# First attention: where the exponentials of a block's first eight heads are made

## The chip, the cores and the metric

The kernel runs on one core of a Trainium2 chip. The metric is the device time of one execution in microseconds (us): 2570.55 us, the median of three executions (2569.45 to 2571.15). TensorE (PE in the rows; PEld is its weight load) multiplies matrices, VectorE (DVE), ScalarE (ACT) and GpSimd (POOL) do elementwise work, and SyncE (SP) issues transfers. Each engine works through its own queue in order and waits there on semaphores.

## The reference

Four layers, each of them a gated attention followed by a gated feed-forward part, are applied to x of 32 blocks with 128 tokens and 128 channels. The change concerns only the attention of the first layer:

```python
def _L0_xattn_ref(q_tokens, kv_tokens, Wq, Wk, Wv, Wo):
    q = q_tokens @ Wq.T
    k = kv_tokens @ Wk.T
    v = kv_tokens @ Wv.T
    ...                                  # 16 heads of 8 channels
    scale = 1.0 / jnp.sqrt(jnp.asarray(DK, q.dtype))
    attn = jnp.einsum('bhqd,bhkd->bhqk', q, k) * scale
    attn = jax.nn.softmax(attn, axis=-1)
    out = jnp.einsum('bhqk,bhkd->bhqd', attn, v)
    out = out.transpose(0, 2, 1, 3).reshape(B, T_q, Q_DIM)
    return out @ Wo.T

x = x + jnp.tanh(g_xattn[0]) * _L0_xattn_ref(_layernorm(x, axis=-1), ctx_768, ...)
```

The softmax of a row needs its maximum subtracted before the exponential, or given to it: exp(scale * s - scale * max).

## The kernel before

`attention16` serves the first attention (`affine` false, tag L0) and the second (`affine` true, tag L1); the change touches only the paths of the first. Its work is cut into 32 blocks of 128 tokens and each block into two steps of eight heads, so 64 steps, in four turns of 16 (`units = 2 * BODY`, `BODY = 8`). In this text a step whose number s in its turn is even holds the first eight heads of its block, an odd one the second eight. The order on each engine is written out by hand and is a software pipeline: in step s the engines work on different older steps.

**TensorE** (L623 on). In an even step: the scores of the whole block (`scores`, L588: four matmuls into the banks `S[:, 0]` of the first eight heads and `S[:, 1]` of the second eight), which wait for `shifted` of the step before. Then, in each step, the transposes of the probabilities of step s - 3 (`flip`, L598, two halves of four heads, into the two banks of `T`), in odd steps with the projections of a later block between the halves (L577 to L579), in even steps the output projection (L637) after them, and at last `weigh` of step s - 4 (L610 and L614: values and row sums, into `O`), which counts up `weighed`. In steps 3 and 11 four transposes of the normalised x (L561) come first.

**The two banks of T.** The slots of `T` go round in the order in which they are filled. So in an odd step the second half of `flip` waits until ScalarE has copied the first half out (`kept`, the place two back).

**VectorE.** In each step `shift`: the row maxima of eight heads (L434, a reduction of 128x1024 scores in PSUM to `mx`), then the subtraction of the maxima (L436, PSUM to `pr` in SBUF), which counts up `shifted`. In odd steps there follow `residual` (L444) and `divide` of an older block: the reciprocal of the row sums (L413), which waits for `weighed` of step s - 4, that is for the last `weigh` of the same step s on TensorE, and two multiplications (L418). In steps 0 and 8 come the statistics of the layer norm of a group of four blocks (L127 to L132), in steps 1 and 9, behind `divide`, its normalisation (L144 to L157).

**ScalarE.** In step s: the exponential of step s - 2 (L527, 128x1024 in place in `pr`, counts up `exped`), in steps 3 and 11 the copy of the transposed x (`keep_x`, L498), the copy of the first half of the turned probabilities of step s - 3 (`keep_turned`, L517), in odd steps the copies of a projection (`keep_projections`, L508 and L509; they too wait for `weighed` of step s - 4), and the copy of the second half (L517).

**GpSimd** spreads the keys of a block (L351) and takes the roots of the norm (L137). SP only loads contexts and weights here.

Of the kernel before, what the change touches and what calls it, by code (L numbers as in the profile page):

```python
# [15 lines left out]
ALU = mybir.AluOpType  # L16
# [195 lines left out]


def attention16(nc, C, tag, W, wqT, wkT, wvT, woT, tg, affine, background=(), background_landed=None):

# [48 lines left out]
    def due(m, first):  # L266
        return (m >= 0 or not first) and m < units

    with ExitStack() as ctx:
# [120 lines left out]
        @block.vector  # L390
        def _(v):
            for x in (N.var_ready, st_ready, normed, added):
                v.sem_inc(x, CREDIT)
            for x in (clipped, maxed) if affine else (shifted,):
                v.sem_inc(x, CREDIT)
            vec = Steps(own)
            if affine:
                nc.vector.tensor_scalar(rec[:, :], C.ones, W["L1_bv"], None, ALU.mult).then_inc(bo_done, 1)

            def statistics(i, u):  # L400
                N.statistics(nc, vec, lambda k: C.Xt[:, bass.ds(i, 1), GRP * u + k, :], u)

            def normalise(i, u, turned):
                N.affine(nc, v, vec, i, u)
                if turned is not None:
                    v.wait_ge(filled, done(turned))
                for k in range(GRP):
                    ins = N.apply(nc, st[:, u, k, :], C.Xt[:, bass.ds(i, 1), GRP * u + k, :], u, k)
                ins.then_inc(st_ready, 1)

            def divide(i, b):
                v.wait_ge(weighed, done(units * i + 2 * b + 1))
                nc.vector.reciprocal(rec[:, :], O[:, P:2 * P]).then_inc(vec.done, vec.one())  # L413
                v.wait_ge(out_done, done(BODY * i + b - 2))
                nc.vector.wait_ge(vec.done, vec.count)
                for g in range(2):
                    mine, other = slice(64 * g, 64 * g + 64), slice(64 - 64 * g, 128 - 64 * g)
                    ins = nc.vector.tensor_tensor(oT[mine, b % 2, :], O[mine, 0:P], rec[other, :], ALU.mult)  # L418
                ins.then_inc(normed, 1)

            def shift(i, s, turned):
                n = units * i + s

                if turned is not None:
                    v.wait_ge(filled, done(turned))
                v.wait_ge(scored, done(n))
                bank = S[:, s % 2, :, :].rearrange("p a (j t) -> p (a j) t", j=4)
                x = pr[:, s % 4, :, :]
                if affine:
                    nc.vector.tensor_scalar(x, bank, CLAMP / scale, -CLAMP / scale, ALU.min, ALU.max).then_inc(clipped, 1)  # L430
                    v.wait_ge(clipped, done(n))
                    nc.vector.tensor_reduce(mx[:, s % 4, :], x, AX.X, ALU.max).then_inc(maxed, 1)  # L432
                else:
                    nc.vector.tensor_reduce(mx[:, s % 4, :], bank, AX.X, ALU.max).then_inc(vec.done, vec.one())  # L434
                    nc.vector.wait_ge(vec.done, vec.count)
                    nc.vector.tensor_tensor(x, bank, mx[:, s % 4, :].unsqueeze(2).to_broadcast([P, 8, P]),  # L436
                                            ALU.subtract).then_inc(shifted, 1)

            def residual(i, b):
                v.wait_ge(out_done, done(BODY * i + b))  # L440
                if affine:
                    v.wait_ge(biased, done(BODY * i + b))
                x = C.Xt[:, bass.ds(i, 1), b, :]
                nc.vector.scalar_tensor_tensor(out=x, in0=outp, scalar=tg, in1=x, op0=ALU.mult,  # L444
                                               op1=ALU.add).then_inc(added, 1)

            def of_block(i, b):
                return (i, b) if b >= 0 else (i - 1, b + BODY)

            def turn(i, first, last):  # L450
                for s in range(units + (lo + 4 if last else 0)):
                    if s < units:
                        t, m, l = turning(i, s - 4, last)
                        shift(i, s, None if first and s < 4 else place(t, ("t", m, 1), l))
                    if (s - lo) % 2 == 1 and due(s - lo - 2, first):
                        residual(*of_block(i, (s - lo - 3) // 2))
                    if (s - lo) % 2 == 1 and due(s - lo, first):
                        divide(*of_block(i, (s - lo - 1) // 2))
                    if s == 0:
                        statistics(i, 1)  # L460
                    if s == 1:
                        normalise(i, 1, None if first else place(i - 1, ("x", 1)))
                    if not last:
                        if s == 8:
                            statistics(i + 1, 0)
                        if s == 9:
                            normalise(i + 1, 0, 0 if first else place(i - 1, ("x", 2)))
                v.wait_ge(vec.done, vec.count)
                v.sem_clear(vec.done)
                vec.restart()  # L470

            statistics(0, 0)
            normalise(0, 0, None)
            v.wait_ge(once, 2)
            if affine:
                v.wait_ge(bo_ready, 1)
                bo = C.rows["L1_bo"]
                nc.vector.tensor_tensor(bo, bo, outp, ALU.add).then_inc(bo_added, 1)
                v.wait_ge(bo_added, 1)
                nc.vector.tensor_scalar(bo, bo, tg, None, ALU.mult).then_inc(bo_added, 1)  # L480
            v.wait_ge(vec.done, vec.count)
            v.sem_clear(vec.done)
            vec.restart()
            turn(0, True, False)
            with v.Fori(1, TURNS - 1) as i:
                turn(i, False, False)
            turn(TURNS - 1, False, True)
            v.wait_ge(added, done(NB - 1))

        @block.scalar  # L490
        def _(act):
# [21 lines left out]
            def keep_turned(i, key, last, n):  # L513
                act.wait_ge(weighed, done(n - 2))
                act.wait_ge(filled, done(place(i, key, last)))
                _, m, half = key
                nc.scalar.activation(pT[:, m % 2, 4 * half:4 * half + 4, :],  # L517
                                     T[:, slot(i, key, last), :].rearrange("p (j t) -> p j t", j=4),
                                     ACT.Identity).then_inc(kept, 1)

            def turn(i, first, last):
                for s in range(units + (lt if last else 0)):
                    n = units * i + s
                    if due(s - le, first):
                        act.wait_ge(shifted, done(n - le))
                        x = pr[:, (s - le) % 4, :, :]
                        nc.scalar.activation(x, x, ACT.Exp, scale=scale).then_inc(exped, 1)  # L527
                    if s in X_AT and not (last and X_AT[s] == 2):
                        keep_x(i, ("x", X_AT[s]), last)
                    t, m, l = turning(i, s - lt, last)  # L530
                    if due(s - lt, first):
                        keep_turned(t, ("t", m, 0), l, n - lt)
                    made = projecting(i, s, first, last)
                    if made:
                        keep_projections(*made, made[1][1], BODY * i + (s + 3) // 2)
                    if due(s - lt, first):
                        keep_turned(t, ("t", m, 1), l, n - lt)

            keep_x(None, ("x", 0))
            for b in range(2):  # L540
# [7 lines left out]
        def _(pe):  # L548
# [32 lines left out]
            def scores(i, b, first, last):  # L581
                pe.wait_ge(kept, done(place(*prepared(i, b, first, last))))
                pe.wait_ge(spread, done(BODY * i + b))
                pe.wait_ge(emptied, done(units * i + 2 * b - 1))
                for g in range(2):
                    for p in range(2):
                        rows = slice(64 * g + 32 * p, 64 * g + 32 * p + 32)
                        ins = nc.tensor.matmul(S[:, g, p, :], qk[rows, b % 2, 0, :], kx[rows, b % 2, :, :],  # L588
                                               start=True, stop=True)
                    ins.then_inc(scored, 1)  # L590
# [3156 lines left out]
```

## Time and profile before

| what | value |
|---|---|
| median of three executions | 2570.55 us |
| profiled execution, own time | 2569.32 us |
| its span | 2567.6 us |
| mean granted TensorE clock | 0.871 of full speed |
| busy over the whole span: PE, DVE, ACT, POOL | 82%, 66%, 46%, 39% |
| first attention | about 20 to 275 us of the span |
| in it, from 60 to 260 us: PE, DVE, ACT, POOL busy | 177.1, 192.0, 125.3 and 31.0 us of 200 |

The rows on which the prediction rests stand in a section of their own further down. In a timeline row the first number is the start in microseconds from the start of the span, the second the duration (of the whole group where the row ends in xN), and what stands in square brackets is how long the engine sat idle before it and who released it. Durations of neighbouring rows overlap a little, since an instruction starts while the one before it is still draining; for the length of a chain one therefore takes the distance from start to start. The shares over the whole span mix a dozen stages; only the stage around the change counts here.

### The profile page before, as it was taken

To read this page: it belongs to the slowest core of one execution; us is meant where nothing else is said; L and a number is where in the kernel's file an instruction comes from. 1 tells how busy PE (TensorE), PEld (TensorE's weight loads), DVE (VectorE), ACT (ScalarE), POOL (GpSimd) and SP (SyncE) were. 2 spreads that over 40 slices of the span, in tenths; PEclk is the share of its full clock that TensorE was granted. 3 is DMA by queue.
4 is the path that set the end of the run, shared out by engine and by line. 5 is a ranking of instruction groups with operands and counts; after the bars stand their busy time and mean duration, and the time that the engine had idled before them with its cause. 6 is when DMAs were issued, how large, how long until landed. Compare 5 with 4: busy or idle time off the path is not lost. (4 is left out here: it accounts for less than half of the span.)

```text
span 2567.6 us, 48394 instructions
## 1 busy us (share of the span) xinstructions
PE 2117.3 (82%) x16587; PEld 1581.7 (62%) x16587; DVE 1688.8 (66%) x5161; ACT 1180.5 (46%) x2392; POOL 1004.0 (39%) x1262
## 2 busy tenths in 40 slices
PE   5888666995688979995999999979968887887595
PEld 3666546995465646663788788846634444665574
DVE  6999632444799967763666566556569888048563
ACT  3666214663466632220555555546636555134242
POOL 1111073332566738870333333320036655115233
PEclk9999687997799989995999999989967777569698
DMA  7000511114100000002000000000000000410213
GB/s 265 8 10 2 84 50 48 47 47 145 43 8 7 2 1 1 1 3 39 5 6 5 5 6 6 3 1 1 1 10 11 15 12 9 120 41 9 66 49 122
DMA packets 67307, 84.24 MB, mean 33 GB/s; under 512 B 9307, under 2 KB 54973, under 8 KB 66085
## 3 DMA queue, kind: packets, MB, share of 16 engines
q1 hardware_dynamic: 61480, 70.79, 9.4%
q0 software_dynamic: 5632, 10.94, 1.4%
q8 instruction: 113, 1.85, 0.3%
q14 instruction: 82, 0.66, 0.1%
HBM read 55.61 MB, written 26.79 MB: 32 GB/s over the span
## 5 line engine op out<-in xcount | busy, mean ns | idle before, releaser
L1636 POOL TENSOR_TENSOR L_pr<-L_pr,L_rc 128x992 f32<-128x992 f32 (+1 forms) x128 | 130.7, 1042 | 315.1 <-DVE L_rc L1690 315.1
L1675 DVE TENSOR_REDUCE L_mx<-L_S 128x8 f32<-128x992 f32 (+1 forms) x128 | 82.4, 685 | 147.5 <-PE L_S L1836 147.5
L517 ACT ACTIVATE L_pT<-L_T 128x512 f32<-128x512 f32 x256 | 146.7, 603 | 44.6 <-PE L_T L598 42.5
L598 PE MATMUL L_T<-sec_const,L_pr 128*128 128x128 f32 x1024 | 158.5, 291 | 2.1 <-ACT L_pT L517 0.2
L598 PEld LDWEIGHTS L_T<-sec_const,L_pr 128*128 128x128 f32 x1024 | 116.4, 146 | 67.8 <-issue 35.0
L358 POOL TENSOR_TENSOR L_pr<-L_pr,L_mx 128x1024 f32<-128x1024 f32 x64 | 121.4, 1896 | 81.6 <-DVE L_mx L432 81.4
L527 ACT ACTIVATE L_pr<-L_pr 128x1024 f32<-128x1024 f32 x128 | 137.0, 1071 | 12.0 <-POOL L_pr L358 8.9
L1213 DVE TENSOR_TENSOR L0f_hT<-L0f_sg,L0f_U 128x512 f32<-128x512 f32 x72 | 49.5, 688 | 138.3 <-ACT L0f_sg L1287 138.3
L610 PE MATMUL L_O<-L_pT,L_V 128*32 128x128 f32 x2048 | 139.9, 280 | 0.0
L614 PE MATMUL L_O<-L_pT,L_units 128*32 128x128 f32 x2048 | 139.9, 280 | 0.0
L351 POOL TENSOR_TENSOR L_kx<-L_qk,sec_const 128x512 f32<-128x512 f32 x64 | 66.5, 1040 | 176.9 <-ACT L_V L509 176.7
L1074 POOL DMA_INDIRECT tile_out<-L0f_yg,L0f_idx x72 | 70.9, 985 | 139.5 <-DVE L0f_yg L1223 134.3
L2211 PE MATMUL L2f_H<-sec_f,L2f_xnT 128*128 128x512 f32 x256 | 118.0, 604 | 0.0
L870 ACT ACTIVATE L1f_sg<-L1f_G 128x512 f32<-128x512 f32 x80 | 47.5, 597 | 152.1 <-PE L1f_U L894 152.0
L610 PEld LDWEIGHTS L_O<-L_pT,L_V 128*32 128x32 f32 x2048 | 104.8, 112 | 19.6 <-issue 11.8
L588 PE MATMUL L_S<-L_kx,L_qk 32*128 32x512 f32 x512 | 77.9, 677 | 41.0 <-DVE L_pr L436 24.0
L2173 ACT ACTIVATE L2f_r<-L2f_H,L2f_wt 128x512 f32<-128x512 f32 x128 | 87.9, 687 | 45.8 <-PE L2f_H L2211 39.5
L614 PEld LDWEIGHTS L_O<-L_pT,L_units 128*32 128x32 f32 x2048 | 104.7, 112 | 0.0
L2624 PEld LDWEIGHTS L_tb<-L_D,L_E 128*128 128x128 f32 x256 | 52.3, 298 | 83.0 <-issue 83.0
L2624 PE MATMUL L_tb<-L_D,L_E 128*128 128x128 f32 x256 | 57.7, 398 | 54.1 <-POOL L_D L2351 53.7
L904 PEld LDWEIGHTS L1f_Y<-sec_f,L1f_aT 128*128 128x128 f32 x640 | 82.0, 192 | 32.1 <-issue 31.3
L2433 DVE MATCH_REPLACE8 L_Wk<-L_more,L_Wk 128x128 f32<-128x128 f32 x384 | 101.5, 275 | 0.0
(574 smaller groups left out, 6219.0 us busy)
## 6 DMA issues: line engine op xcount, KB each, us to landing
conv_Tz<-kpad SPq DMA_DIRECT2D x8, 1024.0 KB, 6.9
sec_f<-in_sec_f SPq DMA_DIRECT2D x1, 6692.0 KB, 21.0
L_ctxT<-in_ctxT SPq DMA_DIRECT2D x32, 192.0 KB, 2.5
tile_in<-L0f_blank SPq DMA_DIRECT2D x1, 5200.0 KB, 32.4
L0f_xg<-tile_in SPq DMA_DIRECT2D x80, 65.0 KB, 1.9
sec_f<-in_sec_f SPq DMA_DIRECT2D x1, 4630.0 KB, 14.2
xnT<-tile_out SPq DMA_DIRECT2D x8, 512.0 KB, 7.1
xn<-tile_out SPq DMA_DIRECT2D x8, 512.0 KB, 7.7
```

Of the source, the lines that this page charges most:

```text
L358: nc.gpsimd.tensor_tensor(x, x, mx[:, s % 4, :].unsqueeze(2).to_broadcast([P, 8, P]), ALU.subtract).then_inc(shifted, 1)
L517: nc.scalar.activation(pT[:, m % 2, 4 * half:4 * half + 4, :], T[:, slot(i, key, last), :].rearrange("p (j t) -> p j t", j=4), ACT.Identit ...
L527: nc.scalar.activation(x, x, ACT.Exp, scale=scale).then_inc(exped, 1)
L598: ins = nc.tensor.transpose(T[:, slot(i, ("t", m, half), last), j * P:(j + 1) * P], pr[:, m % 4, 4 * p + h, :], C.ident)
L610: nc.tensor.matmul(O[32 * c:32 * c + 32, 0:P], V[:, b % RINGV, 4 * c + h, :], pT[:, m % 2, 2 * h + p, :], start=(h == 0), stop=(h == 3))
L614: ins = nc.tensor.matmul(O[32 * c:32 * c + 32, P:2 * P], units4[:, h, :], pT[:, m % 2, 2 * h + p, :], start=(h == 0), stop=(h == 3))
L1636: ins = nc.gpsimd.tensor_tensor(pr[:, s % 4, :, cols], pr[:, s % 4, :, cols], rc[:, s % 2, j, :].unsqueeze(2).to_broadcast([P, 8, w]), ALU ...
L1675: nc.vector.tensor_reduce(mx[:, s % 2, j, :], S8[:, :, cols], AX.X, ALU.max).then_inc(vec.done, vec.one())
L2173: nc.scalar.activation(r[:, s % 2, e, :], H[:, e, :], ACT.Relu, scale=wt[:, i % 2, j, e:e + 1]).then_inc(relued, 1)
L2211: nc.tensor.matmul(H[:, e, :], F.xnT[:, (2 * i + u) % RING, k * P:(k + 1) * P], We[:, 512 * e:512 * e + 512], start=True, stop=True).then_ ...
L2433: nc.vector.match_replace(wk[:, h, :], best[:, h, :], src[:, h, :], TAKEN).then_inc(vec.done, vec.one())
L2624: ins = nc.tensor.matmul(tb[:, 0:P], E[:, n % 2, h, :], D[:, n % 2, h, :], start=(h == 0), stop=(h == H3 - 1))
```

## The change

In the first attention, for even steps only:

- VectorE no longer subtracts. It multiplies the eight maxima (128x8) by -scale in place, and this small instruction counts up `shifted`.
- ScalarE makes the exponentials of an even step with eight instructions of one head each (128x128), straight from the banks of `S[:, 0]` to `pr`, with the negated maximum as bias. They stand at the end of ScalarE's step s itself and not at the start of step s + 2.
- The exponential of an odd step stays one instruction over `pr`, and stands now at the start of the next (even) step, no longer one step later.
- TensorE's `scores` also wait for `exped` of the block before, since ScalarE now reads `S[:, 0]`.

```diff
@@ def shift @@
                     nc.vector.tensor_reduce(mx[:, s % 4, :], bank, AX.X, ALU.max).then_inc(vec.done, vec.one())
                     nc.vector.wait_ge(vec.done, vec.count)
-                    nc.vector.tensor_tensor(x, bank, mx[:, s % 4, :].unsqueeze(2).to_broadcast([P, 8, P]),
-                                            ALU.subtract).then_inc(shifted, 1)
+                    if s % 2 == 0:
+                        nc.vector.tensor_scalar(mx[:, s % 4, :], mx[:, s % 4, :], -scale, None, ALU.mult).then_inc(shifted, 1)
+                    else:
+                        nc.vector.tensor_tensor(x, bank, mx[:, s % 4, :].unsqueeze(2).to_broadcast([P, 8, P]),
+                                                ALU.subtract).then_inc(shifted, 1)
@@ ScalarE, def turn @@
-                    if due(s - le, first):
+                    if affine and due(s - le, first):
                         act.wait_ge(shifted, done(n - le))
                         x = pr[:, (s - le) % 4, :, :]
+                        nc.scalar.activation(x, x, ACT.Exp, scale=scale).then_inc(exped, 1)
+                    if not affine and s % 2 == 0 and due(s - 1, first):
+                        act.wait_ge(shifted, done(n - 1))
+                        x = pr[:, (s - 1) % 4, :, :]
                         nc.scalar.activation(x, x, ACT.Exp, scale=scale).then_inc(exped, 1)
...
                     if due(s - lt, first):
                         keep_turned(t, ("t", m, 1), l, n - lt)
+                    if not affine and s % 2 == 0 and s < units:
+                        act.wait_ge(shifted, done(n))
+                        for j in range(8):
+                            ins = nc.scalar.activation(pr[:, s % 4, j, :], S[:, 0, j // 4, j % 4 * P:j % 4 * P + P], ACT.Exp,
+                                                       bias=mx[:, s % 4, j:j + 1], scale=scale)
+                        ins.then_inc(exped, 1)
@@ TensorE, def scores @@
                 pe.wait_ge(emptied, done(units * i + 2 * b - 1))
+                if not affine:
+                    pe.wait_ge(exped, done(units * i + 2 * b - 2))
```

ScalarE's queue over one block in the first turn, from the odd step's first copy on, as it stood before (`L_pT<-L_T` are the copies of a turned half, `L_qk` and `L_V` those of a projection, `L_pr<-L_pr` the exponentials over eight heads; in brackets the semaphores waited for):

```order
L517 ACTIVATE L_pT<-L_T 128x512 [waits L0_filled,L0_weighed]
L508 ACTIVATE L_qk<-L_T 128x256 [waits L0_weighed,L0_filled]
L509 ACTIVATE L_V<-L_T 128x4x4x8
L517 ACTIVATE L_pT<-L_T 128x512 [waits L0_filled,L0_weighed]
L527 ACTIVATE L_pr<-L_pr 128x1024 [waits L0_shifted]
L517 ACTIVATE L_pT<-L_T 128x512 [waits L0_filled,L0_weighed] x2
L527 ACTIVATE L_pr<-L_pr 128x1024 [waits L0_shifted]
```

And the same stretch now, beginning with the exponentials of the even step ahead of it (`L_pr<-L_S,L_mx`, one and seven of one head each):

```order
L550 ACTIVATE L_pr<-L_S,L_mx 128x128 [waits L0_shifted]
L550 ACTIVATE L_pr<-L_S,L_mx 128x128 x7
L522 ACTIVATE L_pT<-L_T 128x512 [waits L0_filled,L0_weighed]
L513 ACTIVATE L_qk<-L_T 128x256 [waits L0_weighed,L0_filled]
L514 ACTIVATE L_V<-L_T 128x4x4x8
L522 ACTIVATE L_pT<-L_T 128x512 [waits L0_filled,L0_weighed]
L536 ACTIVATE L_pr<-L_pr 128x1024 [waits L0_shifted]
L522 ACTIVATE L_pT<-L_T 128x512 [waits L0_filled,L0_weighed] x2
```

Both kinds of exponential stand where a large one stood before the first copy of the odd step, but what they wait for differs: the one before was that of the odd step two back, the eight now are those of the even step just begun.

VectorE's queue over one block of the same turn before:

```order
L434 TENSOR_REDUCE L_mx<-L_S 128x8 [waits L0_scored,L0_filled]
L436 TENSOR_TENSOR L_pr<-L_S,L_mx 128x1024 [waits L0_own]
L434 TENSOR_REDUCE L_mx<-L_S 128x8 [waits L0_scored,L0_filled]
L436 TENSOR_TENSOR L_pr<-L_S,L_mx 128x1024 [waits L0_own]
L444 SCALAR_TENSOR_TENSOR X<-L_outb,tgs,X 128x128 [waits L0_out_done]
L413 RECIPROCAL L_rec<-L_O 128x128 [waits L0_weighed]
L418 TENSOR_TENSOR L_oT<-L_O,L_rec 64x128 [waits L0_own,L0_out_done]
```

And now:

```order
L436 TENSOR_REDUCE L_mx<-L_S 128x8 [waits L0_scored,L0_filled]
L439 TENSOR_SCALAR L_mx<-L_mx 128x8 [waits L0_own]
L436 TENSOR_REDUCE L_mx<-L_S 128x8 [waits L0_scored,L0_filled]
L441 TENSOR_TENSOR L_pr<-L_S,L_mx 128x1024 [waits L0_own]
L449 SCALAR_TENSOR_TENSOR X<-L_outb,tgs,X 128x128 [waits L0_out_done]
L415 RECIPROCAL L_rec<-L_O 128x128 [waits L0_weighed]
L420 TENSOR_TENSOR L_oT<-L_O,L_rec 64x128 [waits L0_own,L0_out_done]
```

Only the first subtraction of the block has given way to the small multiplication; the rest of the order stands as it was.

## Rows read from the trace of the kernel before

**Rows 1.** The head of the page: span and instructions.

```profile
span 2567.6 us, 48394 instructions
```

**Rows 2.** PE, PEld, DVE, ACT, POOL busy from 60 to 260 us; PEclk, DMA share, GB/s.

```profile
60.00:260.00 200.00, 177.11 (x2584) 130.44 (x2581) 192.00 (x313) 125.25 (x218) 31.03 (x30) 0.97 0.02 6
```

**Rows 3.** Waits from 80 to 260 us: in total, times, longest.

```profile
ACT L_qk L508 <- PE L_O L614: 42.7, 23, 2.1
...
PE L_S L588 <- DVE L_pr L436: 16.8, 23, 2.1
...
PEld L_T L598 <- ACT L_pT L517: 13.2, 30, 0.8
```

**Rows 4.** Timeline of VectorE over one block.

```profile
162.34 1.22 DVE L434 TENSOR_REDUCE L_mx<-L_S 128x8 f32<-128x1024 f32 x1
163.59 1.22 DVE L436 TENSOR_TENSOR L_pr<-L_S,L_mx 128x1024 f32<-128x1024 f32 x1
...
167.38 0.95 DVE L413 RECIPROCAL L_rec<-L_O 128x128 f32<-128x128 f32 x1
...
169.06 1.23 DVE L434 TENSOR_REDUCE L_mx<-L_S 128x8 f32<-128x1024 f32 x1
```

**Rows 5.** Timeline of TensorE in the same block.

```profile
164.37 0.39 PE L577 MATMUL L_T<-L_xnT,sec_x 128*128 128x128 f32 x2
...
165.22 0.66 PE L598 MATMUL L_T<-sec_const,L_pr 128*128 128x128 f32 x4
165.80 0.30 PE L610 MATMUL L_O<-L_pT,L_V 128*32 128x128 f32 x2
...
167.26 1.14 PE L588 MATMUL L_S<-L_kx,L_qk 32*128 32x512 f32 x8 [0.38 <-DVE L_pr L436]
```

**Rows 6.** Timeline of ScalarE there.

```profile
160.54 0.27 ACT L509 ACTIVATE L_V<-L_T 128x128 f32<-128x128 f32 x1
160.70 0.61 ACT L517 ACTIVATE L_pT<-L_T 128x512 f32<-128x512 f32 x1
...
164.56 0.60 ACT L517 ACTIVATE L_pT<-L_T 128x512 f32<-128x512 f32 x1 [0.23 <-PE L_T L598]
166.95 0.38 ACT L508 ACTIVATE L_qk<-L_T 128x256 f32<-128x256 f32 x1 [1.79 <-PE L_O L614]
```

**Rows 7.** ScalarE later in the program: two copies with bias (timeline); exponentials with bias (group).

```profile
780.89 0.62 ACT L506 ACTIVATE L_qk<-L_T,sec_x 128x128 f32<-128x128 f32 x2 [1.79 <-PE L_O L614]
781.40 0.28 ACT L509 ACTIVATE L_V<-L_T 128x128 f32<-128x128 f32 x1
...
L2515 ACT ACTIVATE L_E<-L_S,L_nmax 128x128 f32<-128x128 f32 x128 | 45.0, 364 | 45.8 <-DVE L_nmax L2436 27.4 <-issue 18.4
```

**Rows 8.** Small operations of VectorE: min, median, max ns.

```profile
L148 DVE TENSOR_SCALAR L_x_newton<-L_x_newton x7: 170/170/170, 31.6 to 214.9; 128x4 f32<-128x4 f32 x7
```

**Rows 9.** Timeline of VectorE over a block with statistics and normalisation.

```profile
145.15 1.23 DVE L434 TENSOR_REDUCE L_mx<-L_S 128x8 f32<-128x1024 f32 x1 [0.20 <-PE L_T L598]
...
151.70 0.95 DVE L413 RECIPROCAL L_rec<-L_O 128x128 f32<-128x128 f32 x1
...
155.62 1.22 DVE L434 TENSOR_REDUCE L_mx<-L_S 128x8 f32<-128x1024 f32 x1
```

**Rows 10.** TensorE after two idle stretches: timeline, and stretches of 1 us (PEclk third from the end).

```profile
151.58 1.35 PE L588 MATMUL L_S<-L_kx,L_qk 32*128 32x512 f32 x8 [2.06 <-DVE L_pr L436]
152.86 1.97 PE L598 MATMUL L_T<-sec_const,L_pr 128*128 128x128 f32 x8
...
153.00:154.00 1.00, 1.00 (x6) 1.00 (x7) 0.85 (x6) 0.00 (x0) 0.00 (x0) 0.50 0.00 0
...
221.69 1.14 PE L588 MATMUL L_S<-L_kx,L_qk 32*128 32x512 f32 x8 [1.21 <-ACT L_pT L517]
222.76 1.09 PE L598 MATMUL L_T<-sec_const,L_pr 128*128 128x128 f32 x8
...
222.00:223.00 1.00, 1.00 (x10) 0.24 (x4) 0.90 (x2) 0.59 (x1) 0.34 (x1) 1.00 0.00 0
```

## The prediction, written before the changed kernel ran

> **What bounds the kernel now.** I read the page's head for the span [rows 1] and then only the stage that the change touches. The busy times from 60 to 260 us [rows 2] show VectorE at 192.0 of 200 us, TensorE at 177.1, ScalarE at 125.3: VectorE has no room and sets the pace. The reader is to see in the waits [rows 3] who waits for it: TensorE's scores wait for the subtraction in every block (23 times). Two other waits are small or cost nothing today, but matter below. ScalarE's projection copies wait 42.7 us for TensorE's `weigh`, and TensorE's second half of transposes waits 30 times, 0.4 us on average, for ScalarE to copy out the first half. Last, the timelines. VectorE goes from one block's first reduction to the next in 169.06 - 162.34 = 6.72 us without a gap [rows 4]. TensorE idles 0.38 us per block, ahead of its scores [rows 5], so its own work is 6.72 - 0.38 = 6.34 us.
>
> **What is removed and added on VectorE.** Of 64 subtractions 32 go. From start to start one holds the engine for about 1.15 us (its record is 1.22 [rows 4], less the 0.08 us by which the next starts early; I take the record as the upper bound). The multiplication of 128x8 that replaces it is priced by the same kind of operation on 128x4 at 0.170 us [rows 8], with its start delay 0.22 us. VectorE thus loses 0.93 us per block, 30 us in all. If it stayed the bound, that would be the gain. It does not, as the next part shows.
>
> **What is added on ScalarE.** Eight exponentials of 128x128 with a bias operand, out of PSUM. The nearest row is the pair of 128x128 copies with bias: 781.40 - 780.89 = 0.51 us for two, 0.255 each from start to start, and an Exp with bias from PSUM has the same 364 ns record [rows 7]. Eight hold the engine for 2.04 us; the large exponential took 1.07. The lower bound is the spacing of a 128x128 copy without bias, 160.70 - 160.54 = 0.16 us [rows 6], 1.28 us for eight; the upper one is no overlap at all, 8 x 0.364 = 2.91 us.
>
> Here the trace and a rule differ. The Trainium skill, "ScalarE: Activation LUTs", section "What ACT_TABLE_LOAD costs", gives an ACTIVATE with a [128,1] pointer bias about 280 ns plus 0.833 ns per element, and an overlap of about 93 ns back to back. By it one such instruction is 387 ns, eight hold the engine for 2.35 us, and the forecast would be 9 us higher (29 blocks x 0.31); the rows with 364 and 255 ns are lower, and I go by them.
>
> **The wait that this makes.** ScalarE has time enough in total (125 of 200 us busy). What counts is where the eight stand: in ScalarE's queue right ahead of the first copy of the odd step. Follow one block round, X being the start of the eight:
>
> 1. The eight: 2.04 us. Queued behind them is the copy of the first turned half (L517).
> 2. That copy, until TensorE starts on the second half of transposes, which needs its bank: 165.22 - 164.56 = 0.66 us [rows 5, 6]. X + 2.70.
> 3. Second half of transposes, until `weigh` starts: 165.80 - 165.22 = 0.58 us [rows 5].
> 4. `weigh`, until what waits for it starts: 166.95 - 165.80 = 1.15 us [rows 5, 6]. X + 4.43.
> 5. VectorE's `divide` waits for just this `weigh`. From the reciprocal to the next reduction: 169.06 - 167.38 = 1.68 us [rows 4].
> 6. The reduction: 163.59 - 162.34 = 1.25 us [rows 4], the multiplication 0.22 us. Then ScalarE may begin the next eight.
>
> The ring is 2.04 + 0.66 + 0.58 + 1.15 + 1.68 + 1.25 + 0.22 = 7.58 us per block, against 6.72 before. Each link is a queue's order or a semaphore, so no phase can shorten it. Before, the ring was open: the exponential ahead of that copy was of an older step, whose input had long been there. The rest of the block fits beside it: scores start at X + 4.4 (their new wait for `exped` is over at X + 2.2), the odd subtraction is done at X + 2.5, and ScalarE, released by `weigh` at X + 4.43, needs 0.28 + 0.16 + 0.48 + 0.96 + 0.96 us for the projection, one copy, one large exponential and two copies, and is free at X + 7.3, 0.3 us early. On TensorE the idle time rises to 7.58 - 6.34 = 1.24 us per block.
>
> **The sum over the stage.** `divide` and `weigh` exist from the third block on, so the ring turns 29 times.
>
> - 17 plain blocks: 7.58 - 6.72 = +0.86 us each, +14.6 us.
> - 6 blocks with statistics and normalisation: before 155.62 - 145.15 = 10.47 us [rows 9]. Now the statistics hide in VectorE's new idle time, the normalisation stands in the ring: its reciprocal-to-reduction is 155.62 - 151.70 = 3.92 instead of 1.68, so the ring is 7.58 + 2.24 = 9.82. -0.65 us each, -3.9 us.
> - 6 blocks behind them, with the copy of x: it comes between the eight and the first turned half, and the projection waits for its bank. TensorE starts the second half when the projection (165.22 - 164.37 = 0.85 us from start to start, a short wait for the copy in it, so I take 0.70 [rows 5]) is through, not at X + 2.70 but X + 3.40. +0.86 + 0.70 = 1.56 us each, +9.4 us. Before, this block took 162.34 - 155.62 = 6.72 like the others [rows 4, 9].
> - The clock in these 6: ahead of them TensorE sits idle about 3.5 us (1.24 + 2.24). The rows show that after an idle 2.06 us the granted clock fell to 0.50, that is 1.2 GHz, and eight transposes took 1.97 us; after 1.21 us idle it stayed at 1.00 (2.4 GHz) and they took 1.09 us [rows 10]. If projection, second half and `weigh` all ran at the low level, 0.70 + 0.58 + 1.15 us would grow by 0.8 of itself, 1.9 us; if the clock is back by then, nothing. I take 1.2 us each, +7.2 us. The 1.24 us of the plain blocks I take as no fall, by that second row.
>
> The first blocks (no ring yet) and the drain I take at 0, with 2 us either way: VectorE is 0.93 us quicker there and ScalarE 0.97 us slower.
>
> 14.6 - 3.9 + 9.4 + 7.2 = +27.3 us. The profiled execution took 2569.32 us itself (span 2567.6 [rows 1]), which makes 2596.6. The median of the runs lies 1.2 us above that execution; the forecast is 2597 us. The later stages have the same instructions, and nothing but their start moves.
>
> **Rivals.**
>
> - *The ring does not close, and TensorE becomes the bound.* Were the eight cheap, the block would fall to TensorE's own 6.34 us: 23 blocks x -0.38 and 6 x -0.93 is -14 us, 2556 us. This decides from one point on: the eight would have to hold ScalarE for less than 2.04 - 0.86 = 1.18 us, 0.147 us each. For it speaks that VectorE loses 30 us of work; against it that even the copy without bias is spaced at 0.16 us [rows 6]. 6%.
> - *Nothing measurable.* A ring of about 6.7 us, or gains in the six normalisation blocks and the ends that offset it: eight exponentials at the lower bound give 7.58 - 0.76 = 6.82, and the sum 29 x -0.76 = -22 lower, 2575 us. Just that is within the measurement. 4%.
> - *The clock falls in plain blocks too.* If 1.24 us idle once a block is enough, transposes and `weigh` grow by 1.4 us in up to 17 more blocks, +24 us: 2621 us. The rows speak against it (1.21 us idle, no fall), but there such a stretch stood alone, here it would come in every block. 12%.
> - *The ring without its additions:* no fall of the clock at all and the copy of x hidden: 14.6 - 3.9 + 6 x 0.86 = +16 us, 2587 us. 13%.
> - The forecast itself, 65%.
>
> **Range and chances.** The lower end takes in the last rival and half of the gap to the lower bound of the eight: 2578 us. The upper one takes in the clock rival nearly whole, or the eight at 0.30 us each with the clock as forecast (+10): 2618 us. A difference of about 0.2%, 5 us, is what can be told from no change. Slower 0.90, the same 0.04, faster 0.06.
>
> **What would show each step right or wrong.** In the profile after: the eight at 255 ns from start to start; VectorE's reductions of even steps 7.6 us apart in plain blocks; VectorE busy about 74% between 60 and 260 us instead of 96%, idle 1.8 us ahead of each reciprocal with TensorE's `weigh` as releaser; TensorE's second half waiting for ScalarE's copy about 1.2 us in each block; no wait of the scores for `exped`. Wrong would be: reductions 6.4 us apart (the ring is open), or TensorE waiting ahead of its scores (another wait rules), or a mean granted clock well under the 0.97 of before [rows 2] (the clock rival).

## The result, and the profile after

| | before | changed |
|---|---|---|
| median of the executions | 2570.44 us (2569.45 to 2571.15, four) | 2600.53 us (2596.97 to 2606.01, four) |
| profiled execution, its span | 2567.6 us | 2604.2 us |
| next stage's first statistics begin | 278.39 us | 305.83 us |

The ratio is 1.0121, 95% interval 1.0109 to 1.0134: slower by 30 us, where 27 were forecast. The profiled execution is the slowest of the four, 36.6 us longer in span than that of before, and 27.4 of them lie in the first attention.

Busy times from 60 to 260 us (columns: PE, PEld, DVE, ACT, POOL busy, then granted clock, DMA share, GB/s), and the waits from 80 to 260 us (total, times, longest), to be held against [rows 2, 3]:

```profile
60.00:260.00 200.00, 157.24 (x2222) 115.31 (x2222) 147.25 (x284) 130.54 (x346) 29.83 (x29) 0.93 0.02 6
...
ACT L_qk L513 <- PE L_O L631: 46.0, 21, 4.0
DVE L_rec L415 <- PE L_O L631: 40.2, 21, 4.4
PEld L_T L615 <- ACT L_pT L522: 27.2, 27, 1.6
PE L_T L615 <- ACT L_pT L522: 19.3, 16, 1.4
...
DVE L_mx L436 <- PE L_S L605: 0.2, 1, 0.2
```

VectorE is down from 192.0 to 147.3 us busy of 200, and a wait is there that was not in the top rows before: its reciprocal for TensorE's `weigh`, in every block. The wait of TensorE's weight load for ScalarE's copy has doubled (13.2 us before, 27.2 now). No engine is full; that is how a ring looks in the busy times. The ring itself, in the timelines of VectorE, ScalarE and TensorE over one plain block:

```profile
111.67 1.23 DVE L436 TENSOR_REDUCE L_mx<-L_S 128x8 f32<-128x1024 f32 x1
112.93 0.17 DVE L439 TENSOR_SCALAR L_mx<-L_mx 128x8 f32<-128x8 f32 x1
...
117.58 0.96 DVE L415 RECIPROCAL L_rec<-L_O 128x128 f32<-128x128 f32 x1 [1.72 <-PE L_O L631]
...
119.26 1.23 DVE L436 TENSOR_REDUCE L_mx<-L_S 128x8 f32<-128x1024 f32 x1
...
113.14 2.17 ACT L550 ACTIVATE L_pr<-L_S,L_mx 128x128 f32<-128x128 f32 x8 [0.19 <-DVE L_mx L439]
115.14 0.65 ACT L522 ACTIVATE L_pT<-L_T 128x512 f32<-128x512 f32 x1
...
115.85 0.66 PE L615 MATMUL L_T<-sec_const,L_pr 128*128 128x128 f32 x4 [1.15 <-ACT L_pT L522]
```

From the multiplication to the eight, to the copy, to the second half of transposes, to `weigh`, to the reciprocal, to the next reduction: 119.26 - 111.67 = 7.59 us, against 6.72 in [rows 4]. Each link's waiter starts when its releaser is done. Now a normalisation block and the block behind it, that with the copy of x (an x block below; VectorE, then TensorE, then a stretch of 1 us):

```profile
92.17 1.22 DVE L436 TENSOR_REDUCE L_mx<-L_S 128x8 f32<-128x1024 f32 x1
...
102.00 1.23 DVE L436 TENSOR_REDUCE L_mx<-L_S 128x8 f32<-128x1024 f32 x1
...
106.17 0.49 PE L592 MATMUL L_T<-L_xnT,sec_x 128*128 128x128 f32 x2 [3.06 <-ACT L_xnT L503]
106.99 1.06 PE L615 MATMUL L_T<-sec_const,L_pr 128*128 128x128 f32 x4
...
107.00:108.00 1.00, 1.00 (x8) 0.67 (x7) 0.00 (x0) 0.00 (x0) 0.00 (x0) 0.50 0.00 0
```

The normalisation block takes 102.00 - 92.17 = 9.83 us (10.47 before [rows 9]), the next one 111.67 - 102.00 = 9.67. In it TensorE waits 3.06 us for the copy of x, the clock has then fallen to 0.50, and four transposes take 1.06 us instead of 0.66. VectorE and ScalarE stand still meanwhile.

### The profile page after: what moved, and what is told of

Read it like the earlier page. It is cut to its first block and busy times, and to the rows that moved or that the text cites. A ratio compares the mean times of both kernels' runs of the same rounds, so it can differ in the third digit from the quotient of the medians.

```text
span 2604.2 us, 48636 instructions
## 1 busy us (share of the span) xinstructions
PE 2133.0 (82%) x16587; PEld 1588.2 (61%) x16587; DVE 1660.9 (64%) x5161; ACT 1213.3 (47%) x2616; POOL 1003.8 (39%) x1262
## 5 line engine op out<-in xcount | busy, mean ns | idle before, releaser
L415 DVE RECIPROCAL L_rec<-L_O 128x128 f32<-128x128 f32 x64 | 60.9, 952 | 66.6 <-PE L_O L631 66.4
## 6 DMA issues: line engine op xcount, KB each, us to landing
L_ctxT<-in_ctxT SPq DMA_DIRECT2D x32, 192.0 KB, 2.5
```

## The experiments

The first four were run together with the kernel before, and so were the other four; from the top they have 4, 10, 4, 10, 10, 6, 5 and 2 executions. The last number in each table row is the ratio to the kernel before with its interval.

| kernel | median | ratio |
|---|---|---|
| all eight behind the first copy | 2556.03 us | 0.9950 (0.9933 to 0.9966) |
| split, three and five | 2567.87 us | 0.9993 (0.9984 to 1.0003) |
| places alone | 2607.86 us | 1.0157 (1.0140 to 1.0174) |
| no bias operand | 2572.88 us | 1.0022 (1.0009 to 1.0036) |
| eight in place, but not in x blocks | 2574.0 us | 1.0014 (1.0004 to 1.0023) |
| split by three, but not in x blocks | 2552.35 us | 0.9931 (0.9915 to 0.9948) |
| split by two, but not in x blocks | 2554.69 us | 0.9936 (0.9922 to 0.9950) |
| sixteen instructions | 2665.17 us | 1.0370 (1.0351 to 1.0389) |

### The places alone

Both exponentials go where the change put them, but the subtraction stays and nothing is added:

```diff
@@ against the changed kernel @@
-                    if s % 2 == 0:
-                        nc.vector.tensor_scalar(mx[:, s % 4, :], mx[:, s % 4, :], -scale, None, ALU.mult)...
-                    else:
                         nc.vector.tensor_tensor(x, bank, mx...to_broadcast([P, 8, P]), ALU.subtract)...
...
-                        for j in range(8):
-                            ins = nc.scalar.activation(pr[:, s % 4, j, :], S[:, 0, ...], ACT.Exp, bias=mx[...], scale=scale)
+                        x = pr[:, s % 4, :, :]
+                        ins = nc.scalar.activation(x, x, ACT.Exp, scale=scale)
...
-                if not affine:
-                    pe.wait_ge(exped, done(units * i + 2 * b - 2))
```

> The kernel before with the places alone of the change: the subtraction stays in every step and the exponential stays one instruction over pr, but that of an even step stands at the end of ScalarE's step s and that of an odd step at the start of the next. Theory: the ring closes with one large exponential of 0.96 us and the subtraction of 1.15 us in it: 0.96 + 0.66 + 0.58 + 1.15 + 1.68 + 1.25 + 1.15 = 7.4 us per plain block, normalisation blocks about 10.5 as before (VectorE has no less work), blocks with the copy of x 8 us and more; in all 2587 to 2600 us, although no instruction was added. Rival (the eight small instructions are the cost): 6.7 us per block, 2570 us, no change.

VectorE in a plain block of this kernel, and TensorE's wait in it:

```profile
190.88 1.22 DVE L436 TENSOR_REDUCE L_mx<-L_S 128x8 f32<-128x1024 f32 x1
...
196.73 0.96 DVE L415 RECIPROCAL L_rec<-L_O 128x128 f32<-128x128 f32 x1 [0.72 <-PE L_O L624]
...
198.41 1.22 DVE L436 TENSOR_REDUCE L_mx<-L_S 128x8 f32<-128x1024 f32 x1
...
195.00 0.66 PE L608 MATMUL L_T<-sec_const,L_pr 128*128 128x128 f32 x4 [1.28 <-ACT L_pT L519]
```

7.53 us per block (7.4 expected) without one added instruction, and 38 us slower in all. The rival that the eight small instructions are the cost is out: where an exponential of the step just begun stands ahead of the first copy, the ring closes. The whole was above the range expected (2600 at most): the x blocks took 9.3 to 10.6 us, not "8 and more", and the normalisation blocks kept their 10.47.

### The eight without the bias operand

```diff
@@ against the changed kernel @@
-                            ins = nc.scalar.activation(..., ACT.Exp, bias=mx[:, s % 4, j:j + 1], scale=scale)
+                            ins = nc.scalar.activation(..., ACT.Exp, scale=scale)
```

> The changed kernel with the eight exponentials made without the bias operand (the maximum is not taken off for those heads). Theory: the spacing of a 128x128 activation falls from 0.255 to about 0.16 us, the eight from 2.04 to 1.28 us, and with the ring's slope of one the plain block falls by 0.76 to 6.8 us; normalisation blocks to 9.1 us; in all about 2575 to 2582 us. Rival (the slowdown comes from ScalarE reading S while VectorE reads it, or from the clock): the time stays within 5 us of the changed kernel's 2600 us.

ScalarE, and VectorE over one of the x blocks and the next:

```profile
170.31 1.47 ACT L550 ACTIVATE L_pr<-L_S 128x128 f32<-128x128 f32 x8 [0.19 <-DVE L_mx L439]
171.59 0.68 ACT L522 ACTIVATE L_pT<-L_T 128x512 f32<-128x512 f32 x1
...
192.09 1.22 DVE L436 TENSOR_REDUCE L_mx<-L_S 128x8 f32<-128x1024 f32 x1
...
199.69 1.23 DVE L436 TENSOR_REDUCE L_mx<-L_S 128x8 f32<-128x1024 f32 x1
...
206.59 1.22 DVE L436 TENSOR_REDUCE L_mx<-L_S 128x8 f32<-128x1024 f32 x1
```

The eight hold ScalarE for 171.59 - 170.31 = 1.28 us, 0.16 each, and the plain block falls to 6.90 us: 0.72 us less on ScalarE, 0.70 less in the block. The slope of one holds. ScalarE still reads all of `S[:, 0]` here, in the same place of its queue, and in the places alone, where it does not read `S` at all, the block was still 7.53 us long: a clash in PSUM is not the cause. The total, 2573 us, was 2 us below the range. The x block shown took 7.60 us with no fallen clock, 0.70 above its plain neighbour: the term for the copy of x, measured by itself. One more x block took 7.61 us; in the other four the clock fell, and they took 8.53 to 9.22 us.

### Sixteen instructions

```diff
@@ against the changed kernel @@
-                        for j in range(8):
-                            ins = nc.scalar.activation(pr[:, s % 4, j, :], S[:, 0, j // 4, j % 4 * P:j % 4 * P + P], ...)
+                        for k in range(16):
+                            j, c = k // 2, k % 2 * 64
+                            ins = nc.scalar.activation(pr[:, s % 4, j, c:c + 64], S[:, 0, j // 4, j % 4 * P + c:j % 4 * P + c + 64], ...)
```

> The changed kernel with each head's exponential cut into two of 64 columns, sixteen instructions in the same place. From the rows, 128 columns fewer shorten the spacing by 0.12 us (256 to 128 wide: 0.28 to 0.16), so 64 columns are spaced at about 0.195 us: 3.1 us instead of 2.04. Theory (slope of one): plain blocks 7.60 + 1.1 = 8.7 us, in all about 32 us above the changed kernel, 2625 to 2640 us. Rival (ScalarE has slack, the ring is not what binds): no change.

ScalarE, TensorE and VectorE over one plain block, and a stretch of it:

```profile
175.23 3.39 ACT L551 ACTIVATE L_pr<-L_S,L_mx 128x64 f32<-128x64 f32 x16
178.39 0.71 ACT L522 ACTIVATE L_pT<-L_T 128x512 f32<-128x512 f32 x1
...
179.16 0.66 PE L616 MATMUL L_T<-sec_const,L_pr 128*128 128x128 f32 x4 [2.10 <-ACT L_pT L522]
...
180.00:181.00 1.00, 1.00 (x24) 0.93 (x20) 0.00 (x0) 0.00 (x0) 0.00 (x0) 0.50 0.08 16
...
173.77 1.22 DVE L436 TENSOR_REDUCE L_mx<-L_S 128x8 f32<-128x1024 f32 x1
...
183.54 1.23 DVE L436 TENSOR_REDUCE L_mx<-L_S 128x8 f32<-128x1024 f32 x1
```

The sixteen held ScalarE for 3.16 us as expected, but the plain block took 9.77 us here and 10.13 in most others, not 8.7, and the whole was 25 us above the range expected. The 1.0 to 1.4 us on top are the clock: TensorE now idles 2.1 us in the block shown (2.0 to 2.6 in the plain ones), and in or right behind that its clock falls to 0.50 in nearly all plain blocks too. That is the prediction's clock rival, with its price of 1.4 us, at a longer idle time. In the changed kernel TensorE's longest wait in a plain block was 1.34 us (once 1.42), and there the clock stayed at 1.00.

### The eight in place, but not where x is copied

In the seven odd steps with the copy of x (those of the six x blocks of the sum and one in the second block of the stage) the eight stand behind the first copy, everywhere else where the change put them:

```diff
@@ against the changed kernel, ScalarE @@
                     if due(s - lt, first):
                         keep_turned(t, ("t", m, 0), l, n - lt)
+                    ahead = 8 if s not in X_AT or (last and X_AT[s] == 2) else 0
+                    if not affine and s % 2 == 1 and s < units and ahead < 8:
+                        act.wait_ge(shifted, done(n - 1))
+                        for j in range(ahead, 8):
+                            ins = nc.scalar.activation(pr[:, (s - 1) % 4, j, :], S[:, 0, ...], ACT.Exp, bias=mx[:, (s - 1) % 4, j:j + 1], scale=scale)
+                        ins.then_inc(exped, 1)
...
+                    ahead = 8 if s + 1 not in X_AT or (last and X_AT[s + 1] == 2) else 0
+                    if not affine and s % 2 == 0 and s < units and ahead:
-                        for j in range(8):
+                        for j in range(ahead):
```

> The changed kernel, except that in the six odd steps with the copy of x (and the first of the kernel) the eight stand behind the copy of the first turned half, as in the first experiment; in all other blocks they stay where the change put them. Theory (ring, plus in these six blocks the copy of x in the ring and a fallen clock): the other blocks stay at 7.6 us and 9.8 us, the six fall from a mean of 9.8 to about 6 to 6.7 us, and the granted clock stays at 1.00, since TensorE's idle 3.5 us ahead of them shrink by the part that the eight and the copy of x took; in all about 20 us less than the changed kernel, 2575 to 2583 us. Rival (these blocks are slow by a clock that falls whatever stands in them): they stay above 8 us, in all 2590 us or more.

VectorE over an x block and a plain one, TensorE's projection in the x block, and the clock there:

```profile
96.13 1.22 DVE L436 TENSOR_REDUCE L_mx<-L_S 128x8 f32<-128x1024 f32 x1
...
101.90 1.22 DVE L436 TENSOR_REDUCE L_mx<-L_S 128x8 f32<-128x1024 f32 x1
...
109.50 1.23 DVE L436 TENSOR_REDUCE L_mx<-L_S 128x8 f32<-128x1024 f32 x1
...
97.50 0.49 PE L601 MATMUL L_T<-L_xnT,sec_x 128*128 128x128 f32 x2 [0.25 <-ACT L_xnT L503]
...
98.00:99.00 1.00, 1.00 (x16) 0.83 (x19) 0.97 (x2) 1.00 (x5) 0.00 (x0) 1.00 0.03 8
```

The six x blocks fell from 9.84 us on average to 5.77 or less, the plain ones stayed at 7.60, the whole came to 2574 us, 1 us under the range expected, and the x blocks were shorter than the 6 to 6.7 us expected: 26 of the changed kernel's 30 us went with the place of seven instruction groups. 5.77 us is VectorE's own work. The clock did not fall, for with the ring open the idle stretch itself was gone: TensorE's projection waits 0.25 us for the copy of x, against 3.06 in the changed kernel.

### The eight behind the first copy

The same edit with `ahead = 0` in all steps.

> The changed kernel with all eight exponentials moved from the end of ScalarE's even step to the odd step, behind the copy of the first turned half and ahead of the projection copies. Nothing else moves. Theory (the ring through the eight, the copy, the second half of transposes, weigh, divide): the ring is open, since the copy is no longer behind the eight. But another closes: scores start S, first half of the odd step's transposes copied from S + 4.02, the eight from S + 4.50, the last of them done and its semaphore seen at S + 6.7, and the next scores wait for exped. So about 6.7 us per plain block, as before the change; blocks with normalisation 9.5 to 9.8 instead of 10.47; in all 2560 to 2575 us, TensorE's scores waiting for ScalarE. Rival (the eight cost what they do wherever they stand, by ScalarE's work or by reading PSUM beside VectorE): still 7.3 us or more per block, 2590 to 2600 us.

TensorE and ScalarE in one block:

```profile
164.63 1.14 PE L605 MATMUL L_S<-L_kx,L_qk 32*128 32x512 f32 x8 [0.40 <-ACT L_pr L545]
...
162.41 2.17 ACT L545 ACTIVATE L_pr<-L_S,L_mx 128x128 f32<-128x128 f32 x8
```

Same instructions, same number, other place: 45 us faster than the changed kernel and 14 us faster than before, a little better than the range expected. The second ring is there, with the scores waiting for the eight: 6.74 to 6.9 us in most plain blocks, and less (6.37 in most) right behind an x block. What I had not counted on were the x blocks at 5.78 us.

### The split, and the split but for x

Three (then two) of the eight ahead of the first copy, five (six) behind it: the edit above with `ahead = 3` in all steps; then with `ahead = 3` or `2` only where no x is copied, and 0 there.

> The changed kernel with the eight exponentials split: three stay at the end of ScalarE's even step, five go behind the copy of the first turned half in the odd step. Theory (rings): the first ring is 5.54 + 3 x 0.255 = 6.3 us, the second (scores, transposes, copy, five exponentials, scores) about 5.9 us, both under TensorE's own 6.34 us, so TensorE paces plain blocks at 6.35 to 6.45 us, VectorE idles 0.5 us per block, normalisation blocks 9.5 to 9.6 us; in all 2552 to 2562 us, faster than both kernels. Rival (work, not place): at least as slow as the changed kernel, 2590 us or more.

> The two best places together: three of the eight ahead and five behind the first copy in plain blocks, all eight behind it in the blocks with the copy of x. Theory: plain blocks 6.31 us as with the split, x blocks 5.8 us and normalisation blocks 9.47 us as with all eight behind; 17 x 6.31 + 6 x 5.8 + 6 x 9.47 = 199 us for 29 blocks against 217.4 before; in all about 2550 to 2555 us, 1 to 5 us faster than all eight behind the copy. Rival (the x block's 5.8 us came from slack that the slower plain blocks had left): the x blocks take 6.3 us or more, in all 2554 to 2560 us, no gain over all eight behind.

> As the kernel ahead of it, but with two of the eight ahead and six behind in plain blocks. Theory: the first ring is 0.26 us shorter (6.05), the second 0.26 longer (6.2), and TensorE's own work of about 6.3 us paces both kernels: within 2 us of the split by three. If instead the first ring was what held 6.31, plain blocks fall to 6.2 us and the whole by about 2 us.

VectorE in the split by three (an x block and a plain one), then in the split by three that spares the x blocks (the two plain blocks behind an x block):

```profile
151.79 1.23 DVE L436 TENSOR_REDUCE L_mx<-L_S 128x8 f32<-128x1024 f32 x1
...
160.33 1.23 DVE L436 TENSOR_REDUCE L_mx<-L_S 128x8 f32<-128x1024 f32 x1
...
166.64 1.22 DVE L436 TENSOR_REDUCE L_mx<-L_S 128x8 f32<-128x1024 f32 x1
```

```profile
94.82 1.22 DVE L436 TENSOR_REDUCE L_mx<-L_S 128x8 f32<-128x1024 f32 x1
...
101.19 1.23 DVE L436 TENSOR_REDUCE L_mx<-L_S 128x8 f32<-128x1024 f32 x1
...
107.49 1.22 DVE L436 TENSOR_REDUCE L_mx<-L_S 128x8 f32<-128x1024 f32 x1
```

The split by three missed its range (2568 instead of 2552 to 2562 us). Its plain blocks were about as computed, 6.31 us (6.35 to 6.45 expected), but I had left the x blocks out of the sum: 8.54 us here, with the copy of x and a fallen clock in the first ring again. Spared there, the split gives 2552.35 us, the fastest kernel of the study, 0.69% under the kernel before. In the two blocks shown, the second and third after a normalisation, it takes 6.37 and 6.30 us, and the x block 5.77. Two ahead instead of three is the same within the interval (2.3 us apart in the median, 2 expected at most; the next stage begins at 256.47 and 256.41 us): TensorE shows next to no idle time in the plain blocks of either, so its own work of 6.3 us paces both. Against all eight behind the copy the gain in the whole is 3.7 us between medians that were not measured together, with intervals that overlap (0.9915 to 0.9948 and 0.9933 to 0.9966), so there it is likely and not shown. In the stage it is plain: the next one begins at 256.41 instead of 262.94 us, each in one profile.

### Both kernels once more

> The changed kernel once more, for a second profile. Theory: the plain blocks are 7.60 us and the normalisation blocks 9.83 us again, since no clock is in them; the six blocks with the copy of x differ from the first profile by up to 1 us each, as the clock falls at other moments; the stage ends 25 to 29 us later than in the kernel before, and what the whole time differs by beyond that lies in the later stages. Rival (all of the 36.7 us of the first profile is the change's): stage and whole repeat within 2 us.

> The kernel before once more, for a second profile: the stage ends at 278 us within 1 us again, and the later stages differ from the first profile by a few microseconds, as the times between 2566 and 2579 us of the executions so far say.

First row of the next stage's statistics in the second profile of the changed kernel:

```profile
305.06 1.06 DVE L1110 BATCH_NORM_STATS2 L0f_stats<-X 128x6 f32<-128x128 f32 x5 [2.72 <-DVEq L1098]
```

and in that of the kernel before, with its span:

```profile
span 2573.3 us, 48394 instructions
...
278.23 2.03 DVE L1093 BATCH_NORM_STATS2 L0f_stats<-X 128x6 f32<-128x128 f32 x10 [2.72 <-DVEq L1081]
```

The stage repeats within 0.8 us (305.83 and 305.06; 278.39 and 278.23): it costs 27 us. Plain and normalisation blocks repeat at 7.60 and 9.83 us, and the x blocks differ from the first profile by up to 1.1 us, as expected but for that 0.1. What comes after it does not: 2604.2 - 305.8 = 2298.4 and 2598.4 - 305.1 = 2293.3 us in the changed kernel, 2289.2 and 2295.1 in the kernel before. Those stages have the same instructions in both. The first pair of profiles put 9 us of difference there, the second takes 2 us back. That their clock falls at other moments is what the lower granted clock in some of them suggests (0.94 instead of 0.95, 0.70 instead of 0.74 in two of them; in the second profile of the changed kernel they are back at 0.95 and 0.74); no run tests it.

## Why the prediction was right

The forecast was 2597 us, measured 2600.53, and the stage's +27.4 us met the sum of +27.3. Point by point, the periods read from reduction to reduction of the first profile:

| term | predicted | measured |
|---|---|---|
| 17 plain blocks | 7.58 us, +14.6 | 7.59 to 7.76 us (15 of them), 8.14 and 5.66, +13.6 |
| 6 normalisation blocks | 9.82 us, -3.9 | 9.73 to 9.83 us, -3.6 |
| 6 x blocks, ring, copy and clock | 9.5 us, +16.6 | 9.28 to 10.48 us, mean 9.84, +18.7 |
| first blocks and drain | 0 | +1.4 and -2.6 |

The sum is closer than its terms: 2.1 us too little for the x blocks stand against 1.0 too much for the plain blocks and 1.2 for the ends.

- **The ring** was right in each link. The eight hold ScalarE for 115.14 - 113.14 = 2.00 us (2.04 predicted from the pair of copies with bias), the reciprocal to reduction is 1.68 us, as before, and its idle time 1.72 us (1.8 predicted). Its closing was shown by the places alone, its slope by the eight without bias.
- **A link that I missed** is that in steps 13 and 15 of the last turn no projection is made. The second half then goes to a bank that is long free, the ring is open, and block 30 to 31 takes 5.66 us instead of 7.58: the two rows of VectorE are

```profile
281.40 1.23 DVE L436 TENSOR_REDUCE L_mx<-L_S 128x8 f32<-128x1024 f32 x1
...
287.06 1.23 DVE L436 TENSOR_REDUCE L_mx<-L_S 128x8 f32<-128x1024 f32 x1
```

  The kernel thus shows the open ring by itself, at VectorE's own pace, though not as a clean control: with the wait the projection and its two copies are gone too. They are no link of the ring, and 0.70 us of TensorE's time is less than the 1.9 us by which the block is shorter. This block, the first ring period at 8.14 us and the few hundredths of the other 15 together make the difference in the plain blocks' sum.
- **The clock term** was too small: without it the x block is 7.58 + 0.70 = 8.28 us, so it cost 1.0 to 2.2 us, 1.56 on average, where 1.2 was taken between bounds of 0 and 1.9. The upper bound left out that the scores behind `weigh` slow down too: in the longest x block (10.48 us) they took 1.96 us instead of 1.14, and VectorE's next reduction waited 0.21 us for them. The idle stretch was also put in the wrong place. The prediction has about 3.5 us ahead of these blocks; in the profile the normalisation block has stretches of 1.32 and 0.68 us, and the 3.0 to 3.1 us in or right behind which the clock falls lie within the x block, where the projection waits for the copy of x.
- **No wait of the scores for `exped`** shows, as predicted; in the kernel with all eight behind the copy it does.
- **Slips in the working.** The sum gives 2570.55 + 27.3 = 2597.9, not 2597 us. And the threshold of the first rival is wrong: with the eight at 1.18 us the ring only falls to the 6.72 us of before; for TensorE's 6.34 they would have to hold ScalarE for no more than 0.80 us. That makes this rival less likely than it was put, and changes nothing in the sum.
- **The rivals.** The open ring at TensorE's pace was priced at 2556 us. The experiments reached it with the same instructions in other places: the split that spares the x blocks, at TensorE's pace in its plain blocks, took 2552 us; all eight behind the copy took 2556, but with another mixture of blocks, so that figure meets the price by chance. By the rule of the Trainium skill, "ScalarE: Activation LUTs", section "What ACT_TABLE_LOAD costs", the eight are estimated at 2.35 us; this trace has 2.00.
- **Luck** is in the whole: the later stages added some 3 us in the median and 9 in the first profile, which nothing in the prediction foresaw.

## What to carry to other kernels

Work moved to an idle engine costs what stands behind it in that engine's queue. Before moving it, follow one turn from the moved instruction through every queue and semaphore back to itself, and compare that sum with the period of the busiest engine; a share of busy time (ScalarE's 63%) says nothing on it. And when such a ring is found, look for the spot in the queue where the engine waits anyway: here 1.8 us ahead of the projection copy, in which most of the eight fitted, and the loss of 30 us became a gain of 14 to 17.

## What the runs showed of the hardware that I had not expected

- TensorE idle for about 1.3 us once in each plain block of the changed kernel did not lower the granted clock; with 2.0 to 2.6 us once in each (sixteen instructions) it fell in nearly all of them, and a ring with TensorE in it then paid 1.0 to 1.4 us a block.
- The length of the idle stretch alone does not tell whether the clock falls. In the kernel without bias TensorE waits 2.29 to 2.36 us for the copy of x in each of six blocks. Around the first row below the clock fell to 0.50, around the second it stayed at 1.00; it fell in four of the six. In the split by three 1.70 to 1.77 us went with a fall in five of six.

```profile
98.69 0.80 PE L592 MATMUL L_T<-L_xnT,sec_x 128*128 128x128 f32 x2 [2.36 <-ACT L_xnT L503]
...
195.56 0.49 PE L592 MATMUL L_T<-L_xnT,sec_x 128*128 128x128 f32 x2 [2.35 <-ACT L_xnT L503]
```

- An Exp of 128x128 from PSUM is spaced at 0.25 us with a bias operand and at 0.16 us without; one of 128x64 with bias at 0.20 us. Half the columns save a fifth of the time.
